# Attention of both layers rewritten with turned scores, the layer-0 bias added by TensorE

## What was changed

The kernel is written anew around the same stacked scores; the stages after attention keep their arithmetic.

- Layer 0 goes the way of layer 1: scores twice, once for the maxima and once turned with the maxima as rows. Bias and mask are put into the accumulator by TensorE from bf16 tables (three parts of the bias and the mask on 4 x 32 partitions), in strips of 32 output partitions, 8 matmuls of 512 columns for each tile of 8 heads, for both orientations. The f32 blocks are no longer turned; the sum, the least and the subtraction are gone.
- A score tile is 128 x 1024 (two banks); row maxima and exponentials run over it in one instruction. The stacks of two heads lie in rows 0 to 63 and 64 to 127 of one table. V goes through four strips of 32 partitions in turn.
- VectorE splits the maxima in bf16 parts in both layers; the parts of Q and K are taken from PSUM by ScalarE, with TensorE subtracting the part before (identity times -1).
- The layer norms are applied by ScalarE as scale and shift; GpSimd computes both.
- The expert weights are spread over partitions by 16 DMAs for each pair (they were a matmul), and GpSimd multiplies by them, 512 columns at a time; gate and up take two chunks of experts at once.
- No loop: the program of each engine is one list, layer 0 of pairs 0 and 1 first, then 2 and 3 beside layer 1 of 0 and 1. All loads are issued at the front by SyncE. Each use of a PSUM or SBUF slot is named in one table.

```diff
-            def weights(b, c, i):
-                after(act, f"less0{b}", i, c + 1, 4)
-                h = slice(4 * c, 4 * c + 4)
-                act.activation(es[:, b, h], es[:, b, h], ACT.Exp, scale=-1.0).then_inc(sem(f"p0{b}"), 1)
...
+            def weights(l, p, b, c):
+                use = f"T{l}{p}{b}{c}"
+                src = read(act, use)
...
+                free(act.activation(at(f"p{l}{p}{b}{c}")[:].rearrange("p a j q -> p a (j q)"), src[:], ACT.Exp), use)
...
+            def row_max(l, p, b, c):
+                use = f"S{l}{p}{b}{c}"
+                src = read(dve, use)
+                free(dve.tensor_reduce(mx[:, l, p % 2, b, c].rearrange("p a j -> p (a j)"),
+                                       src[:].rearrange("p a (j k) -> p (a j) k", j=4), AX.X, ALU.max), use)
...
+            def normalize(n, p):
+                act.wait_ge(sem(f"shift{n}"), p + 1)
+                for b in range(2):
+                    ins = act.activation(xn[:, p, b], xr[:, p, b], ACT.Identity, bias=shift[:, p, b:b + 1],
+                                         scale=rstd[:, p, b:b + 1])
+                ins.then_inc(sem(f"norm{n}"), 1)
...
+            def add_bias(dst, t, c):
+                for hh in range(2):
+                    h = HALF * hh + 4 * c
+                    for g in range(4):
+                        pe.matmul(dst[32 * g:32 * g + 32, hh], stack4, bias[t][:, g, h:h + 4],
+                                  start=True, stop=False, skip_group_check=True)
...
+            def products(dst, left, right, l, b, c):
+                tok = slice(b * SEQ, (b + 1) * SEQ)
+                for j in range(4):
+                    for hh in range(2):
+                        r = slice(64 * hh, 64 * hh + 64)
+                        ins = pe.matmul(dst[:, hh, j * SEQ:(j + 1) * SEQ], left[r, 4 * c + j, tok], right[r, 4 * c + j, tok],
+                                        start=(l == 1), stop=True, skip_group_check=True)
+                return ins
...
+            def turned(l, p, b, c):
+                w = p % 2
...
+                dst = fill(pe, f"T{l}{p}{b}{c}")
+                if l == 0:
+                    add_bias(dst, "T", c)
+                if c == 0:
+                    pe.wait_ge(sem(f"max{l}{w}{b}_in"), 16 * (p // 2 + 1))
+                filled(products(dst, stacks[f"K{l}{w}"], stacks[f"Q{l}{w}"], l, b, c), f"T{l}{p}{b}{c}")
...
+            def spread_weights(p):
+                freed(sp, f"ct{p}")
...
+                for e in range(EXPERTS):
+                    r = 64 * (e % 2)
+                    src = combT[e:e + 1, p % 2].unsqueeze(1).broadcast_to([1, 64, TOK])
+                    sp.dma_start(cbS[r:r + 64, p % 2, e // 2], src).then_inc(sem(f"spread{p % 2}_in"), 16)
...
+            fixed_rows(0, 0)
+            fixed_rows(1, 0)
+            stack("K", 0, 0, 0)
+            spread_masks()
+            store_windows()
+            stack("K", 1, 0, 0)
+            stack("K", 2, 0, 0)
+            load_windows()
+            fixed_rows(0, 1)
+            stack("K", 0, 0, 1)
+            stack("K", 1, 0, 1)
+            fixed_rows(1, 1)
+            stack("K", 2, 0, 1)
+            stack("Q", 0, 0, 0)
+            stack("Q", 1, 0, 0)
+            stack("Q", 2, 0, 0)
```

More of the change, by code:

```diff
@@ L54, in sem @@
             return sems[name]
[L56 to L70, removed]
@@ L120, in fill @@
[L120 to L134, removed]
@@ new lines, in _ @@
+            load_ctx(1)
+            load_x(0)
+            load(wv[:], wv_d, "wv")
+            load(wo[:], wo_d, "wo")
+            load(bv[:], bv_d, "wo")
+            load_ctx(2)
+            load(gate, gate_d, "gate")
+            load(wg[:], wg_d, "moe")
+            load(wu[:], wu_d, "moe")
+            load(wd[:], wd_d, "moe")
+            load(swd[HID:128], swd_d, "moe")
+            load(rowb[:], rows_d.partition_broadcast(128), "rows")
+            load(u1t, u1t_d, "ffw")
+            load(v1, v1_d, "ffw")
@@ new lines, in _ @@
+            stack("Q", 1, 0, 2)
+            max_rows(0, 1, 1)
+            stack("K", 0, 0, 2)
+            stack("K", 1, 0, 2)
+            stack("K", 2, 0, 2)
+            clear_max_rows(0, 1)
+            stack("K", 0, 0, 3)
+            stack("K", 1, 0, 3)
+            stack("Q", 0, 0, 3)
+            stack("K", 2, 0, 3)
+            stack("Q", 1, 0, 3)
+            max_rows(0, 2, 0)
+            stack("Q", 2, 0, 3)
+            max_rows(0, 2, 1)
+            stack("Q", 0, 1, 0)
+            stack("K", 0, 1, 1)
@@ new lines, in _ @@
+            stack("K", 1, 1, 1)
+            stack("Q", 1, 1, 0)
+            stack("K", 2, 1, 1)
+            stack("Q", 2, 1, 0)
+            stack("Q", 0, 1, 1)
+            stack("Q", 1, 1, 1)
+            stack("Q", 2, 1, 1)
+            max_rows(0, 3, 0)
+            max_rows(0, 3, 1)
+            max_rows(1, 0, 0)
+            max_rows(1, 0, 1)
+            max_rows(1, 1, 0)
+            clear_max_rows(1, 0)
+            stack("K", 0, 1, 2)
+            stack("K", 2, 1, 2)
+            stack("K", 1, 1, 2)
@@ new lines, in _ @@
+            max_rows(1, 1, 1)
+            stack("K", 1, 1, 3)
+            clear_max_rows(1, 1)
+            stack("K", 0, 1, 3)
+            stack("K", 2, 1, 3)
+            spread_weights(0)
+            stack("Q", 0, 1, 2)
+            stack("Q", 1, 1, 2)
+            spread_weights(1)
+            stack("Q", 2, 1, 2)
+            stack("Q", 0, 1, 3)
+            stack("Q", 1, 1, 3)
+            stack("Q", 2, 1, 3)
+            store(0)
+            max_rows(1, 2, 0)
+            max_rows(1, 2, 1)
@@ new lines, in _ @@
+            clear_values(0, 1)
+            scale_queries()
+            clear_values(1, 0)
+            scale_shift(0, 0)
+            scale_shift(0, 1)
+            scale_shift(0, 2)
+            residual(0, 0)
+            residual(0, 1)
+            residual(0, 2)
+            clear_values(1, 1)
+            scale_shift(0, 3)
+            window_t(1)
+            residual(0, 3)
+            gate_power()
+            window_t(3)
+            residual(1, 0)
+            scale_shift(1, 0)
+            residual(1, 1)
@@ new lines, in _ @@
+            scale_shift(1, 1)
+            residual(2, 0)
+            scale_shift(2, 0)
+            residual(2, 1)
+            scale_shift(2, 1)
+            scale_shift(3, 0)
+            router_norm(0)
+            residual(1, 2)
+            scale_shift(1, 2)
+            scale_shift(3, 1)
+            router_norm(1)
+            residual(1, 3)
+            weigh(0, 0)
+            scale_shift(1, 3)
+            weigh(0, 1)
+            residual(2, 2)
+            weigh(0, 2)
+            scale_shift(2, 2)
@@ new lines, in _ @@
+            weigh(0, 3)
+            residual(2, 3)
+            scale_shift(2, 3)
+            weigh(1, 0)
+            weigh(1, 1)
+            weigh(1, 2)
+            weigh(1, 3)
+            scale_shift(3, 2)
+            router_norm(2)
+            scale_shift(3, 3)
+            router_norm(3)
+            weigh(2, 0)
+            weigh(2, 1)
+            weigh(2, 2)
+            weigh(2, 3)
+            weigh(3, 0)
+            weigh(3, 1)
+            weigh(3, 2)
+            weigh(3, 3)
@@ new lines, in top_part @@
+            def top_part(t, l, p):
+                src = read(act, f"{t}{l}{p}")[:, 0:TOK]
+                if t == "Q" and l == 0 and p == 0:
+                    act.wait_ge(sem("wqk_scaled"), 1)
+                if t == "K" and p >= 2:
+                    act.wait_ge(sem(f"stack_K{l}{p % 2}_in"), stack_count("K", l, p - 2))
+                act.activation(parts(t, l, p)[:, 0], src, ACT.Identity, bias=bqk[:, l, "QK".index(t):"QK".index(t) + 1])\
+                   .then_inc(sem(f"{t}top{l}"), 1)
@@ new lines, in _ @@
+            bias_part(0)
+            turned_ctx(1)
+            top_part("K", 0, 0)
+            value_rows(0)
+            bias_part(1)
+            top_part("K", 0, 1)
+            bias_part(2)
+            mid_part("K", 0, 0)
+            normalize(0, 0)
+            last_part("K", 0, 0)
+            normalize(0, 1)
+            turned_x(0, 0)
+            mid_part("K", 0, 1)
+            normalize(0, 2)
+            last_part("K", 0, 1)
+            top_part("Q", 0, 0)
+            gate_squares()
@@ new lines, in _ @@
+            mid_part("Q", 0, 0)
+            turned_x(0, 1)
+            last_part("Q", 0, 0)
+            value_rows(1)
+            top_part("Q", 0, 1)
+            normalize(0, 3)
+            window_t(0)
+            mid_part("Q", 0, 1)
+            window_t(2)
+            last_part("Q", 0, 1)
+            first_ffn()
+            turned_x(0, 2)
+            turned_ctx(2)
+            top_part("Q", 0, 2)
+            turned_max(0, 0, 0)
+            top_part("K", 1, 0)
+            mid_part("K", 1, 0)
@@ new lines, in _ @@
+            weights(0, 0, 0, 0)
+            turned_max(0, 0, 1)
+            last_part("K", 1, 0)
+            mid_part("Q", 0, 2)
+            turned_max(0, 1, 0)
```

(533 more changed lines are left out.)

1654 lines of the change are left out of this document (653 added, 1001 removed), and 25 rows, old and new, of the table SLOTS.

## The computation

```python
x = x + xattn0(layernorm(x), ctx, ctx, mask, Wq, Wk, Wv, Wo, rpe_table)   # softmax(where(mask, min, QK/sqrt(8) + bias)) V
x = x + (gelu((layernorm(x) @ U1) @ V1 + b1) @ U2) @ V2 + b2
x = x + xattn1(layernorm(x), ctx, ctx, ...)                              # softmax(QK/sqrt(8)) V
x = x + moe(layernorm(x))     # 16 experts of width 64, top 8 by a sigmoid gate, and a shared expert
# x, ctx: (8, 128, 128) f32; 16 heads of width 8 in both attentions
```

## The kernel as it stood

| | |
|---|---|
| median of 3 | 290.25 us |
| profiled execution | 289.49 us, span 287.7 us |
| TensorE matmul | 207.7 us busy (72%), 1541 instructions |
| VectorE | 173.4 us (60%) |
| ScalarE | 128.1 us (45%) |
| GpSimd | 82.9 us (29%) |
| granted TensorE clock, mean | 0.852 |

### Its profile

One profiled execution on the slowest core, in us unless ns is written; L12 is line 12 of the kernel. 1 busy time (PEld: TensorE's weight loads), 2 busy tenths in 40 slices (PEclk: granted clock), 3 DMA queues, 4 the chain that ended last, 5 costly groups with the idle time before them and its releaser, 6 DMA issues. The chain is left out here.

```text
span 287.7 us, 4710 instructions
## 1 busy us (share of the span) xinstructions
PE 207.7 (72%) x1541; PEld 152.4 (53%) x1541; DVE 173.4 (60%) x509; ACT 128.1 (45%) x272; POOL 82.9 (29%) x110
## 2 busy tenths in 40 slices
PE   1822778545878677967888797866985978682996
PEld 1411655334657556645667585543764765262683
DVE  4656874238885855488857634579578355715642
ACT  2510565416676491335773832353464622341420
POOL 1402672437155321142452312050512021001000
PEclk9955597795899999968889797979699999576699
DMA  4562811204001210120002200200020002000000
GB/s 124 164 161 76 274 39 38 70 24 93 3 4 43 71 49 4 48 64 0 3 23 68 59 14 0 55 19 2 4 54 5 0 2 59 15 4 0 1 0 18
DMA packets 21895, 12.61 MB, mean 44 GB/s; under 512 B 2966, under 2 KB 20998, under 8 KB 21878
## 3 DMA queue, kind: packets, MB, share of 16 engines
q1 hardware_dynamic: 20790, 11.88, 15.3%
q10 hardware_dynamic: 1088, 0.52, 0.7%
HBM read 5.44 MB, written 0.54 MB: 21 GB/s over the span
## 5 line engine op out<-in xcount | busy, mean ns | idle before, releaser
L412 POOL TENSOR_TENSOR es<-es,mx 128x512 f32<-128x512 f32 x32 | 33.3, 1054 | 37.6 <-DVE mx L715 37.0
L846 DVE TENSOR_TENSOR hT<-gb,bank 128x256 f32<-128x256 f32 x32 | 13.4, 421 | 31.5 <-PE bank L1114 14.1
L1030 PE MATMUL bank<-ident,es 128*128 128x128 f32 x128 | 24.3, 336 | 10.2 <-ACT es L538 10.0
L538 ACT ACTIVATE es<-es 128x512 f32<-128x512 f32 x32 | 19.0, 626 | 27.1 <-POOL es L412 27.0
L371 POOL TENSOR_TENSOR rstd<-ve,half 128x2 f32<-128x2 f32 x16 | 11.2, 698 | 68.3 <-DVE ve L702 68.0
L582 ACT ACTIVATE gth<-bank 128x256 f32<-128x256 f32 (+1 forms) x36 | 13.2, 382 | 32.7 <-PE bank L1100 32.4
L1055 PE MATMUL bank<-pt,va 128*32 128x128 f32 x512 | 27.5, 310 | 0.0
L1100 PE MATMUL bank<-xnT,wg 128*128 128x256 f32 (+1 forms) x72 | 25.9, 445 | 0.0
L1030 PEld LDWEIGHTS bank<-ident,es 128*128 128x128 f32 x128 | 18.3, 173 | 14.2 <-ACT es L538 13.8
L720 DVE TENSOR_TENSOR es<-bank,biasq 128x512 f32<-128x512 f32 x32 | 21.2, 683 | 7.4 <-PE bank L1014 7.3
L1055 PEld LDWEIGHTS bank<-pt,va 128*32 128x32 f32 x512 | 22.4, 123 | 3.0 <-issue 1.2
(11 more groups left out here) (131 smaller groups left out, 383.6 us busy)
## 6 DMA issues: line engine op xcount, KB each, us to landing
kst<-ksp SPq DMA_DIRECT2D x24, 64.0 KB, 2.6
qst<-qsp SPq DMA_DIRECT2D x48, 32.0 KB
kst<-ksp SPq DMA_DIRECT2D x48, 32.0 KB
qst<-qsp SPq DMA_DIRECT2D x24, 64.0 KB, 2.5
biasq<-rel_bias_scratch SPq DMA_DIRECT2D x2, 512.0 KB, 4.5
wg<-in_wg SPq DMA_DIRECT2D x1, 544.0 KB, 3.7
wu<-in_wu SPq DMA_DIRECT2D x1, 544.0 KB, 5.7
wd<-in_wd SPq DMA_DIRECT2D x1, 512.0 KB, 5.5
```

The source lines that it names most:

```text
L412: pool.tensor_tensor(es[:, b, h], es[:, b, h], mx[:, 0, b, h].unsqueeze(2).broadcast_to([128, 4, SEQ]), ALU.subtract).then_inc(sem(f"less0 ...
L538: act.activation(es[:, b, h], es[:, b, h], ACT.Exp, scale=-1.0).then_inc(sem(f"p0{b}"), 1)
L1030: ins = pe.transpose(dst[:, s * SEQ:(s + 1) * SEQ], es[:, b, 4 * c + s], ident[:])
```

## Expected

The prediction took TensorE to bound the kernel, near 195 us busy but waiting less. About 39 us of front, with some 10 us of TensorE work done, plus 210 us for the remaining 185 us gave 250 us, range 224 to 286.

## On the chip

The edit cost 18.9% of the run time.

| | before | after |
|---|---|---|
| median of 10 | 289.85 us | 343.6 us (339.66 to 346.58) |
| profiled execution | 289.49 us, span 287.7 us | 346.37 us, span 344.6 us |
| TensorE matmul busy | 207.7 us (72%) | 192.7 us (56%) |
| VectorE | 173.4 us | 124.8 us |
| ScalarE | 128.1 us | 115.8 us |

The ratio of the times, taken over the faster executions of each kernel, is 1.189 (95% interval 1.179 to 1.199): slower, though every compute engine has less to do.

What follows compares the result with a forecast made beforehand.

Steps and rivals of the forecast that it cites:

- the price of the spreading DMAs: In the tail: the last 16 DMAs spreading expert weights cost over 10 us of issue, so the tail hardly shrinks.
- the last term of the forecast's sum: After the opening loads and stacking: the remaining 185 us of TensorE work, at about 88% busy, take 210 us.
- the front: Start of kernel: 30 loads and 34 slower issues, 14 + 22 + 2.5, about 39 us, with some 10 us of TensorE work done.
- The score products: On TensorE: 512 products, 56 us singly, some 30 us if row halves overlap, against about 41 us for both layers before.
- The bias in strips: On TensorE: 256 bias matmuls of 512 columns, 110 us one after another, some 31 us with strips overlapping about 3.5 times.
- the 88%: TensorE's busy share after the opening loads and stacking: 185 us of work at about 88% busy takes 210 us.
- The strongest way to slower: Halves and strips overlap little, TensorE grows to 235 us, SyncE's list holds it up: near 312 us; slower overall 0.16.

## Looking back

### Why the prediction was wrong

The forecast was 250 us, 224 to 286, and faster; the kernel took 343.6 us, against 289.85 us before.

**The main cause** is the 16 DMAs of each pair that spread the expert weights over partitions. Each reads one row of 1 KB from a single partition of SBUF 64 times, and DMAs that stand next to each other in the queue read neighbouring partitions. A block of 1.05 MB takes 34.4 us, at 30 GB/s, and all four blocks hold TensorE up. With the spreading put back on TensorE, and nothing else undone, the kernel takes 254.16 us: the DMAs cost 89 us, against a gain of 36 us from all the rest.

**The step that failed** is the price of the spreading DMAs: the forecast said that the last 16 of them cost over 10 us of issue. It priced a DMA by its issue on SyncE, 0.66 us, as the DMAs that stack queries and keys show it, and took its data for free. The stacking DMAs read 128 partitions each; these read one, and the block takes 34.4 us. With the same DMAs reading 64 partitions, and so without the weights, an issue was 0.64 us, a DMA landed in 2.0 us instead of 8.1, and the kernel took 256.82 us. The price by issue would have been about right for such a source. The forecast also counted only the last block, as part of the tail; the first two blocks, in the middle, made TensorE wait 62 us, and the last two 46 us.

So the last term of the forecast's sum failed with it: after the front, 185 us of TensorE work were to take 210 us, about 88% busy, because TensorE "waits less". In the kernel after, 175 us of work are left when the first products begin, and they take 303.7 us, 58% busy. Over the whole span TensorE stands idle for 151.9 us, where it did for 80.0 us before.

**Why so much of it was on the path.** GpSimd waited 122.4 us for the four blocks, and TensorE about 107 us in its three longest kinds of wait (45.8 for GpSimd's products, 31.8 for queries whose stacking stood behind a block in SyncE's queue, 29.9 for a layer norm whose scale stood behind the products in GpSimd's list). Less the 17.4 us that the spreading costs when TensorE does it, that is a rough 90 us, close to the 89 us measured. Only the last two blocks held back the expert products themselves; the first two stopped the kernel because an engine and a queue work in order, and what they held back needed none of these weights.

**Not the number of issues, the bytes written or the repeated row.** The DMAs that read 64 partitions were as many and wrote as much, to the same place. With the row first stored to HBM and read from there 64 times, the kernel took 262.14 us. With the same 16 DMAs, still reading one partition each, in the order of experts 0, 4, 8, 12, 1, ..., it took 268.7 us, under the kernel before, and a block 16.3 us.

The order shows that the limit is shared by neighbouring partitions. The Trainium skill, "SBUF — State Buffer", section "Door 1: The DMA port swizzle", says that DMAs reach SBUF by 16 ports, that four partitions in a row lie on one port, and that a port gives about 27 GB/s. The traces agree: a block whose neighbours read the same four partitions runs at 30 GB/s in all and mostly at 21 to 32, with three short rises, and at about 64 GB/s (1.05 MB in 16.3 us) when the neighbours read different fours. That the port is the cause inside the chip is the page's account; the runs show the grouping and the rates.

**What was right, and what was luck.** TensorE was forecast at 195 us busy and is at 192.7. The score products were put at 30 us and measure 29.8 (16.1 + 13.7). The bias in strips was put at 31 us and measures 22.7 (11.6 for the maxima, 11.1 for the turned scores), so part of the agreement in the total is luck: the 8 us that the bias did not take were made up by other work, some of it at a lower clock. The same list of matmuls was busy for 187.9 us in the kernel whose DMAs read 64 partitions, at a mean granted clock of 0.906, against 0.737.

The front was put at 39 us, and the first products begin at 40.89. The last wait before them is for VectorE's copies of the bias table (9.4 us), which the forecast did not name, rather than for the queries; and 17.7 us of TensorE work are done by then, not the 10 us of the forecast. With the spreading on TensorE, what follows the first 40 us is 190.2 us of TensorE work in 216.6 us, 88% busy as forecast, and the total is 254.16 us. That kernel is not the one forecast, as its TensorE spreads the weights for 17.4 us, so the nearness to 250 us tests the 88% and not the sum. The strongest way to slower had been seen in strips that overlap little, with 312 us; the strips overlapped, and the loss came from elsewhere.

### What to carry to other kernels

A DMA has a price at its source as well as an issue: take it from rows with the same kind of source, and if there is none, ask how many partitions it reads. In this kernel a broadcast out of single partitions of SBUF was better made by TensorE, or through HBM, or at least with neighbours in the queue reading partitions that lie apart. And in a list that an engine works through in order, what stands behind a slow transfer waits too, though it needs nothing from it: look for the next instruction after the wait.

### What the hardware showed that was not expected

The busy share of the DMA engines did not tell what they moved: 74% busy at 30 GB/s around the first block of spreading DMAs, and 36% at 81 GB/s around the same block reading 64 partitions. The DMA view of a window around that block, of the kernel after (143 to 178 us) and of the kernel whose DMAs read 64 partitions (145 to 158 us):

```profile
q1 hardware_dynamic: 1280, 1.05, 74.2%
```

```profile
q1 hardware_dynamic: 1280, 1.05, 35.7%
```

The columns are packets, MB and the share of 16 engines in the window: the same bytes in as many packets.

A standstill was also followed by slower work. Before TensorE's wait of 24.8 us for the expert products, the granted clock is 1.00 (262 to 278 us; 1.00 is 2.4 GHz). After it the granted clock is 0.50 (304 to 309.9 us), and the same matmuls take nearly twice as long, until it rises to 0.98 (309.9 to 314 us). L1279 is the gate and up products of the experts (timeline of TensorE, kernel after):

```profile
271.41 1.03 PE L1279 MATMUL two_s<-xnT,wu 128*128 128x256 f32 x4
...
304.61 2.08 PE L1306 MATMUL one_m<-wd,hid_h 128*128 128x128 f32 x8 [24.81 <-POOL hid_h L453]
306.48 1.91 PE L1279 MATMUL two_s<-xnT,wg 128*128 128x256 f32 x4
308.19 1.91 PE L1279 MATMUL two_s<-xnT,wu 128*128 128x256 f32 x4
309.90 1.15 PE L1306 MATMUL one_m<-wd,hid_h 128*128 128x128 f32 x8
```

Four records of L1279 take 1.03 us before the standstill, at 2.4 GHz, and 1.91 us after it, at 1.2 GHz. Over the span the granted clock was 0.737 with the DMAs and 0.840 with the spreading on TensorE.
